# One load each for the query and key weights, six filler matmuls behind the transposes of x

**Trace summary.** One profiled execution on the slowest core, in us unless ns is written; L12 is line 12 of the kernel. 1 busy time (PEld: TensorE's weight loads), 2 busy tenths in 40 slices (PEclk: granted clock), 3 DMA queues, 4 the chain that ended last, 5 costly groups with the idle time before them and its releaser, 6 DMA issues.

```text
span 108.4 us, 2450 instructions; the slowest of 8 cores (104.3 to 108.4 us)
## 1 busy us (share of the span) xinstructions
PE 100.2 (92%) x948; PEld 87.2 (80%) x948; DVE 55.4 (51%) x164; ACT 59.8 (55%) x136; POOL 76.3 (70%) x74
## 2 busy tenths in 40 slices
PE   4928999998999999999999799999999999999990
PEld 2418999677889889888786478899999999999990
DVE  0530056699895958966112665557663134412431
ACT  4110009643737769898941488249978667852320
POOL 5300029999799559398999695967939999998200
PEclk9999999999999999999999999999999999999999
DMA  1799999999799953800199960006967800000001
GB/s 50 63 233 365 248 214 258 354 328 314 234 313 340 336 194 81 364 6 0 27 323 292 414 255 0 6 0 197 404 269 221 316 8 0 0 0 0 0 3 48
DMA packets 5565, 19.18 MB, mean 177 GB/s; under 512 B 1073, under 2 KB 2866, under 8 KB 4018
## 3 DMA queue, kind: packets, MB, share of 16 engines
q1 hardware_dynamic: 5410, 19.03, 54.9%
q10 hardware_dynamic: 144, 0.00, 0.1%
HBM read 18.90 MB, written 0.13 MB: 176 GB/s over the span
## 4 chain that ended last, share of the span: by engine, by line
PE 80%; DVE 8%; DMA 7%; issue 1%; ACT 1%; SPq 0%; DVEq 0%
PE ps L956 7%; PE ps L958 7%; DMA wq<-in_wqT 7%; PE ps L957 7%; PE ps L1252 6%; PE ps L1246 6%; PE ps L1247 6%; PE ps L983 6%; PE ps L1028 4%; PE ps L1074 4%; PE ps L997 4%; PE ps L1143 3%; PE ps L1088 3%; PE ps L1262 3%; PE ps L1031 2%; PE ps L1156 2%
## 5 line engine op out<-in xcount | busy, mean ns | idle before, releaser
L505 POOL TENSOR_TENSOR fw_l<-fw_raw,fw_h 128x768 fp32r<-128x768 f32 (+2 forms) x30 | 50.5, 1721 | 7.7 <-ACT fw_h L532 7.6
L532 ACT ACTIVATE fw_h<-fw_raw 128x768 fp32r<-128x768 f32 (+2 forms) x30 | 22.1, 791 | 0.0
L930 DVE TENSOR_TENSOR hT_l<-ps,hT_h 128x384 fp32r<-128x384 f32 (+1 forms) x10 | 5.3, 530 | 16.1 <-ACT hT_h L532 16.1
L1246 PE MATMUL ps<-fw_h,x_h 128*128 128x384 f32 (+1 forms) x38 | 13.4, 354 | 0.0
L1247 PE MATMUL ps<-fw_l,x_h 128*128 128x384 f32 (+1 forms) x38 | 12.6, 332 | 0.0
L570 ACT ACTIVATE ps<-ps,mx 128x257 f32<-128x257 f32 x16 | 7.1, 447 | 5.8 <-DVE mx L764 3.7
L965 PE MATMUL ps<-ident 128*128 128x512 f32 (+3 forms) x20 | 8.8, 555 | 1.6 <-POOL ident L447 1.6
L1252 PE MATMUL ps<-fw_h,x_l 128*128 128x384 f32 (+1 forms) x38 | 9.7, 335 | 0.0
L650 ACT ACTIVATE sg<-ps,lnt 128x384 f32<-128x384 f32 (+1 forms) x10 | 5.5, 554 | 7.1 <-PE ps L1252 7.0
L983 PE MATMUL ps<-xT,wq 128*128 128x128 f32 x32 | 6.4, 392 | 2.4 <-DMA wq<-in_wqT 2.4
L983 PEld LDWEIGHTS ps<-xT,wq 128*128 128x128 f32 x32 | 6.2, 304 | 2.7 <-issue 2.7
(11 more groups left out here) (155 smaller groups left out, 243.8 us busy)
## 6 DMA issues: line engine op xcount, KB each, us to landing
fw_raw<-in_ffn SPq DMA_DIRECT2D x9, 1152.0 KB, 10.4
ct<-in_ctxT SPq DMA_DIRECT2D x4, 258.0 KB, 10.0
wq<-in_wqT SPq DMA_DIRECT2D x2, 512.0 KB, 7.7
wk<-in_wk SPq DMA_DIRECT2D x2, 512.0 KB, 9.5
cn<-in_ctx SPq DMA_DIRECT2D x4, 256.0 KB, 9.3
wv<-in_wvT SPq DMA_DIRECT2D x1, 1024.0 KB, 13.8
wo<-in_woT SPq DMA_DIRECT2D x1, 1024.0 KB, 15.3
lw<-in_lwT SPq DMA_DIRECT2D x1, 1024.0 KB, 17.7
```

The source lines that it names most:

```text
L505: nc.gpsimd.tensor_tensor(fw_l[s][:, w], fw_raw[s][:, w], f32(fw_h[s][:, w]), ALU.subtract).then_inc(fw_low, 1)
L532: return nc.scalar.activation(dst, src, ACT.Identity)
L1246: mm(dst, x3_h[:, kc, :], weights(fw_h, kc), start=kc == 0, stop=False)
```

**Old kernel.**

| core | span | queries start | queries last | fold starts | second half of wk landed |
|---|---|---|---|---|---|
| 0 | 106.2 | 6.74 | 4.05 | 12.59 (waited 1.80 for wk) | 3.1 + 11.4 |
| 1 | 106.8 | 6.87 | 5.75 | 13.03 (waited 0.40 for wk) | 3.4 + 11.6 |
| 2 | 106.3 | 7.00 | 5.82 | 12.87 | |
| 3 | 107.3 | 8.37 | 5.43 | 13.86 | |
| 4 | 108.3 | 8.25 | 6.69 | 14.87 | |
| 5 | 104.3 | 6.98 | 3.81 | 10.84 | |
| 6 | 108.4 | 8.61 | 6.41 | 15.02 | 4.87 + 9.4 |
| 7 | 105.2 | 7.91 | 3.81 | 11.78 | |

**Task.**

```python
def cross_attention(queries, keys, values, Wq, bq, Wk, bk, Wv, bv, Wo, bo):   # 16 heads of 64
    q = (queries @ Wq.T + bq).reshape(b_s, nq, H, D_K).transpose(0, 2, 1, 3)
    k = (keys @ Wk.T + bk).reshape(b_s, nk, H, D_K).transpose(0, 2, 1, 3)
    v = (values @ Wv.T + bv).reshape(b_s, nk, H, D_V).transpose(0, 2, 1, 3)
    att = softmax(jnp.einsum('bhqd,bhkd->bhqk', q, k) / jnp.sqrt(D_K), axis=-1)
    out = jnp.einsum('bhqk,bhkd->bhqd', att, v)
    return out.transpose(0, 2, 1, 3).reshape(b_s, nq, H * D_V) @ Wo.T + bo

x = x + cross_attention(layernorm(x), ctx, ctx, ...)
x = x + linear_attention(layernorm(x), ...)        # causal, 16 heads of 16, softplus features
x = x + mixture_of_experts(layernorm(x), ...)      # 8 experts, 2 chosen, and a shared one
```

**Change tried.** The two loads of wq halves become one load of 1 MB, and so do the two loads of wk, so that the first context tile is behind all of wk in the queue. TensorE runs six filler units between the transposes and the query matmuls. These wait for all of wq, and go through the inputs inside the loop over pairs of heads. The fold waits once, for all of wk.

```diff
-WARM = {"start": 9, "norm": 8, ...}
+WARM = {"start": 9, "query_weights": 6, "norm": 8, ...}
...
             sp.dma_start(x[:], a["x"]).then_inc(ld["x"], 16)
-            for kc in range(KC):
-                sp.dma_start(wq[:, kc], a["wqT"][:, kc]).then_inc(wq_ld[kc], 16)
-
-            def load_wk(i):
-                w = slice(4 * i, 4 * i + 4)
-                sp.dma_start(wk[:, w], a["wk"][:, w]).then_inc(wk_ld[i], 16)
+            sp.dma_start(wq[:], a["wqT"]).then_inc(ld["wq"], 16)
+            sp.dma_start(wk[:], a["wk"]).then_inc(ld["wk"], 16)
...
-            load_wk(0)
             load_ct(0)
-            load_wk(1)
             sp.dma_start(bk_sb[:], a["bk"]).then_inc(ld["bk"], 16)
...
             transpose_rows(ROWS_BANK[0], xn, xn_ready, 0, xT_made)
 
+            keep_warm(WARM["query_weights"], 1)
             pe.wait_ge(xT_ready["scalar"], 1)
             pe.wait_ge(xT_ready["vector"], 1)
-            for kc in range(KC):
-                pe.wait_ge(wq_ld[kc], 16)
-                for hp in range(HP):
+            pe.wait_ge(ld["wq"], 16)
+            for hp in range(HP):
+                for kc in range(KC):
                     ins = mm(ps[:, Q_BANK[hp // 4] + hp % 4, 0:P], wq[:, kc, hp * P:(hp + 1) * P], xT[:, kc, :],
                              start=kc == 0, stop=kc == KC - 1)
-                    if kc == KC - 1 and hp % 4 == 3:
-                        ins.then_inc(q_made, 1)
+                if hp % 4 == 3:
+                    ins.then_inc(q_made, 1)
 
             def fold(g, dt):
                 if dt == 0:
-                    pe.wait_ge(wk_ld[g], 16)
                     pe.wait_ge(q_ready, g + 1)
...
+            pe.wait_ge(ld["wk"], 16)
             for g in range(2):
                 for dt in range(KC):
                     fold(g, dt)
```

More of the change, by code:

```diff
@@ L60 @@
               5: ((8, 1), (8, 2)), 6: ((9, 0), (9, 1)), 7: ((9, 2),)}
-WARM = {"start": 9, "norm": 8, "features": 3, "mask": 1, "divide": 2, "copy": 1, "center": 1}
+WARM = {"start": 9, "query_weights": 6, "norm": 8, "features": 3, "mask": 1, "divide": 2, "copy": 1, "center": 1}
 SOFT_CAP = 40.0
@@ L261, in f32 @@
             return ap.bitcast(F32)
-        ld = {n: sem(f"{n}_loaded") for n in ("x", "bq", "bk", "bv", "bo", "gate", "wv", "wo", "lw")}
-        wq_ld = [sem(f"query_weights_loaded{kc}") for kc in range(KC)]
-        wk_ld = [sem(f"key_weights_loaded{i}") for i in range(2)]
+        ld = {n: sem(f"{n}_loaded") for n in ("x", "wq", "wk", "bq", "bk", "bv", "bo", "gate", "wv", "wo", "lw")}
         ct_ld = [sem(f"context_transposed_loaded{b}") for b in range(NB)]
```

**Predicted.** The prediction took TensorE on each core to bound the start, the latest fold setting the end one for one. That fold moving from 15.02 to about 14.0 us gave 110.1 - 1.0 = 109.1 us, range 107.8 to 110.7.

**After the run.** Change in run time: -1.3%.

The changed kernel took 108.52 us (median of 6 runs, 108.21 to 108.60); the kernel before took 110.44 us beside it (median of 6 runs, 109.04 to 117.37). The ratio is 0.9871, 95% interval 0.9828 to 0.9913: faster by 1.3%, about 1.4 us.

A forecast was written before the change was run, and what follows sets the result against it.

The forecast's parts named there:

- Every core's end follows the start of its fold: Whole kernel: span less fold start is 93.4 to 93.8 us on all eight cores, so the latest fold sets the time.
- The fillers hold the fast level over the wait for the query weights, 2.6 us saved: Before the queries: six fillers cover the idle gap, so core 6's queries run at 2.4 GHz, saving 2.6 us.
- The way to the other side: Gap behind the fillers, some 1.6 us, leaves one core at the slow level; queries end at 15.9 us, kernel takes 111.0 us.
- The queries start later, since they wait for the whole load of the query weights: Start of queries: one load lands near 9.5 us, 0.9 us after the old start; queries end near 13.4 us on core 6.
- The key weights become the last wait, with the latest fold near 14.0 us: Start of fold: all key weights land near 14.0 us on core 1, moving the latest fold from 15.02 us, gain 1.0 us.

**Why the prediction held, and where a step of it missed.**

The time was forecast at 109.1 us, within 107.8 to 110.7; it was 108.52 us. The direction and the mechanism held; the gain was forecast as 1.0 us and was about 1.4 us.

**The main cause.** The queries, 16 float32 matmuls with the query weights that show as 32 records, run on all eight cores at TensorE's fast level (2.4 GHz) instead of at the slow one (1.2 GHz) for a part of them on six cores. On the slowest core they took 6.41 us before and take 3.81 us now. Without the six fillers, the rest of the change left in, they took 5.21 to 6.58 us on all eight cores and the kernel took 110.70 us in its one undisturbed execution. With the fillers alone they took 3.73 to 4.07 us, pauses left out, and the ratio to the kernel before was 0.9925 (0.9884 to 0.9966).

**Every core's end follows the start of its fold (the 32 matmuls with the key weights, right behind the queries): right.** Span less start of fold was 93.4 to 93.8 us on the eight cores before, and is 93.4 us on the slowest core after. The latest fold moved from 15.02 to 13.39 us, and the longest span from 108.4 to 106.8 us.

**The fillers hold the fast level over the wait for the query weights, 2.6 us saved: right in size.** 6.41 - 3.81 = 2.60 us on the slowest core (I had subtracted 3.84 us, which is the duration of a fold, and had 2.6 us all the same). The six units took 1.46 to 2.25 us, inside the bounds of 1.4 and 2.8 us read from the filler ahead of the transposes. The way to the other side, that the gap left behind them loses the level, did not come about at up to 1.80 us of gap: no span of the six executions' 48 has it in its mean clock (0.995 at least) or its length (106.9 us at most). It is real nevertheless: with two units in place of six, five cores idled 2.07 to 2.48 us, ran their queries in 5.44 us, and the kernel took 109.97 us.

The Trainium skill (TensorE: Matmul & The Clock Gate, Part 1, "What's actually happening") says that "the default state is throttled, and activity releases the throttle". The traces agree: nine filler units at the head of the kernel took 4.21 us, and six units behind them as little as 1.46 us, 0.47 and 0.24 us each.

**The queries start later, since they wait for the whole load of the query weights: right.** I expected the load at about 9.5 us at the latest; it landed at 9.4 us and the latest queries began at 9.58 us, 0.97 us after the latest of before. This is the price of the change.

**The key weights become the last wait, with the latest fold near 14.0 us: wrong.** This term was mis-sized. I took their landing from the latest second half before (15.0 us) less 1 us for the 0.25 MB of context that now follows them. They landed at 12.7 us at the latest, and the fold, due when the queries ended at 13.4 us, never waited for them: the latest fold began at 13.39 us, a gain of 1.6 us on that trace where 1.0 us was forecast. What I left out is that the single load of the query weights, ahead of them, also finishes sooner: with the query weights in halves, the key weights in one load and the fillers in place, the key weights landed at up to 14.0 us, as I had forecast, the fold waited up to 2.27 us for them, and the kernel took 109.22 and 109.46 us. So a part of the gain seems to be of the loads. With the six fillers alone added to the kernel before, the fold stopped halfway for the second half of the key weights: in one trace it landed at up to 15.2 us, in another at 17.2 us on one core, which lost the fast level in a wait of 2.99 us and made an execution of 113.59 us. The step can come true all the same: with two filler units in place of six and the loads as in the change, the key weights landed at 13.3 us on one core, and its fold waited 0.51 us.

The Trainium skill (DMA: Bandwidth & Descriptors, Bandwidth) advises loads of 1 MiB and more for their share of the peak rate, from measurements of loads that GpSimd issued. The traces agree in direction for these, which SyncE issued: one 1 MB load of the query weights was there at 8.4 us in the median of the cores, the second of two 0.5 MB loads at 9.4 us in the kernel before.

What stays open: how the gain divides. The ratios, 0.9925 for the fillers alone and 0.9871 for the whole change, have intervals that overlap, and were taken on different occasions. Whether long rows (8 KB instead of 4 KB for each partition) or one load fewer, with its 0.42 us of issue, makes the single load and what follows it land sooner, was not separated, and neither was the order of the loop over the inputs, which changed with that load. The time of the change with the key weights in halves was not measured undisturbed; in its trace the latest fold began at 13.47 us, which says that this half of the loads mattered little by itself.

**What to carry to other kernels.**

In a kernel on several cores whose slowest core counts, compare the duration of the same instructions across cores: here 3.81 to 6.69 us for the same 32 records showed a loss that the busy share (92%) and the mean clock hid. Where TensorE waits for a first load, filler work that ends before the load lands costs nothing, but it pays only up to the next late load; have what comes next in the queue land by then. A later start can be worth a steadier pace: the queries began 0.97 us later and ended 1.6 us sooner.

**What the runs showed that I had not expected.**

The slow level shows in two ways. Where TensorE had reached the fast level and lost it, the granted clock reads 0.50 for some 3 us, and the mean of the core reads 0.984 (core 3 before: queries 5.43 us). Where it had not yet reached the fast level, the row reads 1.00 while half as many records fit into a microsecond (core 6 before: 6.41 us at mean clock 1.000, and 0.47 us for each of the nine units ahead). Their rate, not the clock row, tells that. The stretches of the queries on core 6 of the kernel before (the stretch, its length, the time with matmul records and their count, the same of weight loads, the granted clock, the DMA share, GB/s):

```profile
9.60:10.60 1.00, 1.00 (x6) 1.00 (x6) 1.00 0.93 308
...
14.30:15.02 0.72, 0.72 (x7) 0.53 (x5) 1.00 0.88 138
```

Six records touch the first microsecond, and seven the last 0.72 us. Core 3 of the same execution, the second line with the fold:

```profile
10.00:11.00 1.00, 1.00 (x7) 0.50 1.13 372
...
13.00:15.00 2.00, 1.95 (x28) 1.00 0.77 190
```

The gap that loses the level is not sharp: 1.80 us was survived in the changed kernel and 1.90 us on core 2 of the kernel with the key weights in halves, while 1.69 us was too long on core 2 of the one without fillers, and was survived on core 7 of the kernel before. Of 150 core spans of the kernel before, taken beside the experiments on cores without the disturbance, 37 carried a mean clock of about 0.984 and three 0.969; of 48 of the changed kernel, none did. Six units are no guarantee, though: of 168 spans of the three other kernels that have them, three, of 108.5 to 109.2 us, carried 0.984, and one, that of the 2.99 us wait, 0.969.
